# Residual combines moved into the next tile's convolution steps, and one input load per tile in place of eight

**Trace summary.** How to read it: one execution, slowest core, us unless ns; L and a number is a source line. 1 busy time by engine, 2 the same in 40 slices (tenths; PEclk the granted TensorE clock), 3 DMA queues, 4 the chain that set the end, 5 groups by cost and what they waited for, 6 DMA issues and landing times.

```text
span 3744.5 us, 42637 instructions; the slowest of 8 cores (3726.1 to 3744.5 us)
## 1 busy us (share of the span) xinstructions
PE 3567.0 (95%) x16272; PEld 1594.6 (43%) x16272; DVE 1284.0 (34%) x1696; ACT 619.2 (17%) x819; POOL 540.4 (14%) x448
## 2 busy tenths in 40 slices
PE   2899999999989999999989999999998999999997
PEld 0344444443434444444434444444443444444443
DVE  1625443333543322222254322233145232332223
ACT  1253222222114000000102300000100320000000
POOL 3356555554200000000000100000000000000000
PEclk9999999999999999999999999999998999999998
DMA  4458666665433333233233433333223333333332
GB/s 113 135 180 247 195 210 203 202 203 152 147 117 102 124 101 102 101 102 102 90 104 120 125 102 102 102 101 102 84 97 124 102 103 103 102 102 103 103 104 92
DMA packets 197496, 468.44 MB, mean 125 GB/s; under 512 B 14992, under 2 KB 101024, under 8 KB 197296
## 3 DMA queue, kind: packets, MB, share of 16 engines
q1 hardware_dynamic: 170496, 369.15, 32.1%
q0 software_dynamic: 26800, 96.58, 6.9%
HBM read 369.20 MB, written 96.47 MB: 124 GB/s over the span
## 4 chain that ended last, share of the span: by engine, by line
PE 92%; DMA 5%; DVE 2%; POOL 1%; issue 0%; SPq 0%; ACT 0%; DVEq 0%; POOLq 0%; ACTq 0%
PE pg L299 90%; DMA poolA<-xT 3%; PE pg L369 1%; PE pg L363 1%; DVE poolC L87 1%; DMA wl<-wscr 0%; DMA hb<-xT 0%; DVE poolB L87 0%; POOL wl L87 0%; SPq L732 0%; DMA w<-w1T 0%; DMA vecsb<-vecs 0%; DVE msk L87 0%; DVE mxb L87 0%; DVE accb L87 0%
## 5 line engine op out<-in xcount | busy, mean ns | idle before, releaser
L299 PE MATMUL pg<-xnh,wh 128*128 128x512 bf16 x4608 | 1752.7, 380 | 81.9 <-DMA wl<-wscr 50.9
L299 PE MATMUL pg<-xnl,wh 128*128 128x512 bf16 x4608 | 1752.2, 380 | 0.0
L299 PE MATMUL pg<-xnh,wl 128*128 128x512 bf16 x4608 | 1751.9, 380 | 0.0
L87 DVE TENSOR_SCALAR si<-pg,vecsb 128x512 f32<-128x512 f32 x256 | 192.1, 750 | 1670.7 <-PE pg L299 1670.5
L299 PEld LDWEIGHTS pg<-xnh,wh 128*128 128x128 bf16 x4608 | 452.1, 98 | 635.1 <-issue 97.3
L299 PEld LDWEIGHTS pg<-xnh,wl 128*128 128x128 bf16 x4608 | 452.1, 98 | 547.6 <-issue 9.2
L299 PEld LDWEIGHTS pg<-xnl,wh 128*128 128x128 bf16 x4608 | 452.0, 98 | 545.9 <-issue 7.8
L87 ACT ACTIVATE sf<-pg 128x512 f32<-128x512 f32 x256 | 152.9, 597 | 1698.1 <-DVE msk L87 990.1
L87 POOL TENSOR_TENSOR wl<-w,wh 128x1024 bf16<-128x1024 f32 x168 | 368.1, 2191 | 403.0 <-ACT wh L87 390.7
L299 PE MATMUL pg<-xch,wh 128*128 128x512 bf16 x768 | 291.5, 380 | 0.4 <-DMA wl<-wscr 0.4
L299 PE MATMUL pg<-xcl,wh 128*128 128x512 bf16 x768 | 291.4, 379 | 0.0
(11 more groups left out here) (58 smaller groups left out, 965.8 us busy)
## 6 DMA issues: line engine op xcount, KB each, us to landing
wh<-wscr SPq DMA_DIRECT2D x252, 512.0 KB, 4.0
wl<-wscr SPq DMA_DIRECT2D x252, 512.0 KB, 4.9
wscr<-wh POOLq DMA_DIRECT2D x84, 512.0 KB, 7.3
wscr<-wl POOLq DMA_DIRECT2D x84, 512.0 KB, 8.7
w<-selT SPq DMA_DIRECT2D x64, 512.0 KB, 8.7
w<-cmpT SPq DMA_DIRECT2D x64, 512.0 KB, 8.6
w<-w1T SPq DMA_DIRECT2D x16, 512.0 KB, 8.9
hb<-xT POOLq DMA_DIRECT2D x32, 256.0 KB, 6.6
```

What stands on the lines that cost most here:

```text
L87: return fn(*a, **k)
L299: last = tensor.matmul(bank[:, :], wop[:, wcol:wcol + P], xop[:, k * TT:(k + 1) * TT], start=(idx == 0), stop=(idx == 23))
```

**Old kernel.**

| what | value |
|---|---|
| measured times | 3745.89 and 4310.01 us |
| profiled execution, its own time | 3746.45 us |
| span of its slowest core (core 4) | 3744.5 us |
| TensorE matmul busy | 3567.0 us, 95% |
| VectorE busy | 1284.0 us, 34% |
| ScalarE busy | 619.2 us, 17% |
| GpSimd busy | 540.4 us, 14% |
| chain that ended last | PE 92%, DMA 5%, DVE 2%, POOL 1% |
| TensorE waited for the load of `wl` | 51.4 us, 4 times |
| TensorE waited for `hb` (first input) | 56.2 us, once |

**Task.**

```python
xn = layernorm(x)                                  # over 1024 channels
# recurrent branch
gate, xa = split(xn @ w_in.T)                      # 1024 -> 2 x 1024
xc    = causal_conv4(xa) + b_conv                  # per channel, over time
f, i  = split(xc @ w_gates.T + b_gates)
alpha = exp(-8 * softplus(forget_base) * sigmoid(f))
u     = sqrt(1 - alpha**2 + 1e-6) * sigmoid(i) * xc
h[t]  = alpha[t] * h[t-1] + u[t]                   # scan over time
s     = (gelu(gate) * h) @ w_out.T
# selection branch: of 8 candidates per output, the one with the largest logit
logits = (xn @ sel_w.T + sel_b).reshape(..., 1024, 8)
comp   = xn @ comp_w[n].T + comp_b[n]              # n = 0..7
g = silu(comp at argmax(logits))
out = x + s * g
```

**Patch.** After an output projection, the eight combines of a tile are no longer emitted at once. The function is kept in `pending_combines`, and in the next tile combine k is emitted behind convolution step k. The last tile is as before. `emit_xload`, which was one load of 256 KB per channel block, is one load of 2 MB for a whole tile, emitted after the last block of `hb` is free. `emit_EL_a`, which also writes poolC, waits for all stores.

```diff
--- before.py
+++ after.py
@@ -187,6 +187,7 @@
         prev_silu = [None]
         prev_silu_tile = [None]
         scr_dma_tok = {}
+        pending_combines = [None]
 
         @block.vector
         def _(vector):
@@ -331,19 +332,19 @@
             pump_split()
             pump_dma()
 
-            def emit_xload(t, k):
+            def emit_xload(t):
                 t0 = t * TT
-                c.needt(gpsimd, "gp", free_hb[k])
+                for k in range(KC):
+                    c.needt(gpsimd, "gp", free_hb[k])
                 ins = gpsimd.dma_start(
-                    out=hb[:, k * TT:(k + 1) * TT],
-                    in_=xT[k * P:(k + 1) * P, t0:t0 + TT])
+                    out=hb.rearrange("p (k t) -> p k t", t=TT),
+                    in_=xT.rearrange("(k p) t -> p k t", p=P)[:, :, t0:t0 + TT])
                 c.inc(ins, "gx", 16)
 
             def emit_LN(t, preloaded=False):
                 t0 = t * TT
                 if not preloaded:
-                    for k in range(KC):
-                        emit_xload(t, k)
+                    emit_xload(t)
                 xtok = ("gx", c.cnt["gx"])
                 bsum, bsq = next_bank(), next_bank()
                 sum_tok = sq_tok = None
@@ -506,6 +507,10 @@
                             xch[:, k * TT:(k + 1) * TT])
                         xc_rdy = ("ve", c.inc(ins, "ve"))
                         free_C[sl] = xc_rdy
+                        if pending_combines[0] is not None:
+                            pending_combines[0](k)
+                            if k == 7:
+                                pending_combines[0] = None
                 c.needt(scalar, "sc", ce_tok)
                 scan_toks = [None] * KC
                 y_toks = [None] * KC
@@ -542,6 +547,7 @@
                     ins = vector.tensor_tensor(SC2, SFk, SIk, OP.mult)
                     ut_tok = ("ve", c.inc(ins, "ve"))
                     free_sf[k] = ut_tok
+                    c.need(vector, "ve", "go", c.cnt["go"])
                     ins = vector.tensor_tensor(
                         SC3, xch[:, k * TT:(k + 1) * TT],
                         xcl[:, k * TT:(k + 1) * TT], OP.add)
@@ -577,8 +583,8 @@
                         xch[:, k * TT:(k + 1) * TT])
                     y_toks[k] = ("ve", c.inc(ins, "ve"))
                     free_B[sl] = y_toks[k]
-                    if t + 1 < nt:
-                        emit_xload(t + 1, k)
+                    if t + 1 < nt and k == KC - 1:
+                        emit_xload(t + 1)
 
                 g2_order = []
                 for p2 in range(4):
@@ -702,7 +708,8 @@
                 s_toks = [None] * KC
                 combine_done = [False] * 8
 
-                def emit_combine(i):
+                def emit_combine(i, t0=t0, s_toks=s_toks,
+                                 silu_toks=silu_toks):
                     combine_done[i] = True
                     xsl = i % 2
                     c.needt(sync, "sync", free_A[xsl])
@@ -755,10 +762,8 @@
                     if t == nt - 1:
                         emit_combine(m)
 
-                for i in range(8):
-                    if t == nt - 1 and combine_done[i]:
-                        continue
-                    emit_combine(i)
+                if t < nt - 1:
+                    pending_combines[0] = emit_combine
 
             gpsimd.wait_ge(c.h["go"], c.cnt["go"])
             gpsimd.wait_ge(c.h["gx"], c.cnt["gx"])
```

**Estimate beforehand.** TensorE was taken to bound the kernel; cutting the loss from 18 to 15 us at each of three tile changes, about 10 us in all, took 3745.9 us to a forecast of 3737 us, range 3706 to 3768.

**Effect.** About level: a run takes 0.33% less time than it did.

| what | before | after |
|---|---|---|
| median of all timed runs | 3748.66 us | 3741.68 us |
| ratio, 95% interval | 1 | 0.9967 (0.9951 to 0.9982) |
| profiled execution, its own span (slowest core) | 3744.5 us | 3736.1 us |
| TensorE matmul busy | 3567.0 us, 95% | 3572.4 us, 96% |
| TensorE waited for `wl` | 51.4 us, 4 times | 35.6 us, 7 times |

On 3746 us the ratio is worth 12.4 us, with 6.7 to 18.4 us as its interval.

What follows compares the result with a forecast made beforehand.

Steps and rivals of the forecast that it cites:

- the prize: At the three tile changes in the middle, about 55 us lost by TensorE in all, with weight loads behind eight combines.
- a loss of 18 us a tile change: At each middle tile change, 49.5 us off TensorE less 31.2 us filled by loaded weight halves: about 18 us lost.
- 15 us to stay: Loss left at each tile change after the change: about 6 us at the second weight load, another 9 at the third.
- the step of the new loop: One convolution with a combine behind it, waiting for all stores: about 10 us, eight steps 80 us against the stage's 83.
- the landing: In each convolution step, the wait for the combine's store to land before the next convolution: 3.9 us.
- 32, 52, 72 and 82: Microseconds after the stage begins when SyncE issues weight halves, behind stores of combines 2, 4, 6 and 7.
- 6 and 9: Microseconds lost at a tile change because the second and third weight loads land late.
- the single input load changes nothing: Its wait lies 500 us ahead of its use, except at the start, where the same bytes move: no change.
- The way to slower: Stores and weight loads slow each other, a step takes 12 us, 12 us more lost a change: near 3782 us.

**Why the prediction was right: the loss was spread over smaller waits and only in part removed.**

The kernel after is faster by 0.33% (ratio 0.9967, 0.9951 to 0.9982), about 12 us of 3746. I had forecast 3737 us, some 10 us less, and within 2%. My range, 3706 to 3768 us, would have held no change at all too, so the time alone says little for the account; the issue times of the weight loads below say more.

**Main cause.** The weight loads for TensorE and the loads and stores of the residual combines share SyncE's queue, and SyncE doesn't issue a weight load until the store ahead of it may go. Before, eight combines stood ahead at each of three tile changes, and TensorE waited 51.4 us in all. Now one or two combines stand ahead of each weight load, but each is slower, and TensorE waits 35.6 us in seven pieces. That this order is the cause was shown by one edit to the changed kernel: with the combine's transfers issued by GpSimd, the bytes unchanged, the loop slower (10.6 us a step) and the weight loads landing no faster, the wait for weights fell to 1.6 us and the kernel took 3699.5 us, in a single execution. Transfers that slow one another lengthen the loop, and so make the held loads later, but with the order changed they hardly held TensorE at all. The Trainium skill ("DMA: Bandwidth & Descriptors", "Anatomy of one DMA — SWDGE (gpsimd) path") says that DMA engines do not wait on semaphores and that the wait happens on the issuing sequencer before dispatch. The traces agree with this rule: every late weight load goes out 0.43 us after the store ahead of it.

**Right: the prize was three waits, and most of it was not won.** I read a loss of 18 us a tile change from the chain; the waits say 17.1 us (51.4 / 3). I expected 15 us to stay; 11.9 us stayed (35.6 / 3). The gain in waiting was 15.8 us on the slowest cores of the two profiles, 14.8 us as the mean of eight cores (48.0 to 33.2 us), and the time moved by 12.4 us with an interval of 6.7 to 18.4 us. That the 10 us forecast lies so near is partly luck: it is a small difference of two losses, of which the second was 3 us a change too high, and the time moved less than the waiting did, for a reason that is open.

**Mis-sized: the step of the new loop.** My sum for a convolution with its combine was 10 us: passes of 3.9 us, overheads of 0.8, a combine of 1.5 and 3.9 us for a store to land. It measured 9.25 us at the second tile change (9.66 and 9.52 us at the others). The term at fault is the landing: I took it from one row of 3.86 us, and over these seven steps it was 2.9 us (20.6 / 7): 3.0 to 3.9 us where weight loads followed the store, and 2.2 us where none did. So the weight loads were issued 31.6, 49.4, 67.9 and 77.6 us after the stage began (I had said 32, 52, 72 and 82), and the waits behind them were 4.88 and 5.75 us, where I had 6 and 9. The account of which load is late, and which is not, held.

**Right: the single input load changes nothing.** Alone it gave a ratio of 0.9998 (0.9987 to 1.0009). With the combines moved and the input loads left as they were, the ratio was 0.9952 (0.9898 to 1.0007), and TensorE's wait for weights, 29.3 us, was that of the whole change.

**What I did not say: the old place had a second limit, close behind the first.** I gave only the queue as what the old place costs. In the kernel before with GpSimd as the issuer of the combines' transfers, the wait for weights fell to 1.1 us and the time moved hardly at all (0.9971, 0.9942 to 1.0). TensorE then waited 41.1 us for banks. VectorE, which runs in order, was at the combines for 56.4 us before it made the copy that the first evacuation needs, and eight banks last TensorE only 42 us. In the kernel before the combines took 41.9 us, so that the banks would have cost only about 12 us over the three changes (estimate); the rest came with the edit, in about equal parts (estimate, no run separates them) from GpSimd's later issue and from weight loads and combines now moving at the same time. Moving the combines takes this limit away. Freeing the queue alone was worth some 11 us, with an interval that reaches zero, and moving alone some 12 us; with both, the kernel took 3699.5 us, some 46 us less.

**The way to slower did not come up.** It needed steps of 12 us. Transfers did land later: the median landing of a combine's load rose from 3.6 to 5.1 us and of its store from 2.4 to 3.3 us. But the load now lands during a convolution, where nobody waits for it, and a step took 9.3 to 9.7 us.

**What to carry to other kernels.**

When a block of work is moved behind single steps of a pipeline, look at what shares its issue queue and its scratch buffer: the loop through the shared buffer sets a pace, here 9.3 to 9.7 us against 5.2 us of matmuls, and an in-order queue passes it on to loads that have nothing to do with it. Give transfers that wait for compute another issuer than the prefetches that must run ahead. When one such edit moves nothing, look for the wait that has stepped in at the same place, and ask of it whether it was hidden there before or came with the edit: here a limit lay close behind, and the freed loads and the new issuer made it bigger.

**What the runs showed of the hardware that I had not expected.**

- The landing of a combine's transfers went with what moved beside them more than with their issuer. In the old place, at the second tile change, a combine took 5.2 us from SyncE with the weight loads held back, and 7.0 us from GpSimd with the weight loads running beside it. Over a whole execution its load and store landed in 3.6 and 2.4 us (medians) in the first case and in 5.0 and 3.2 us in the second; but from SyncE between weight loads, in the kernel after, it was 5.1 and 3.3 us. What GpSimd adds comes before the issue: it issued a store 0.53 us after VectorE's pass, SyncE 0.03 us. It was still the better issuer for the moved combines, where the kernel took 3699.5 us. The Trainium skill ("DMA: Bandwidth & Descriptors", "Issuing engines are not separate DMA queues") says that initiating on several engines saves only the sequencer's time to initiate, usually small; here the time saved was that of a sequencer held by a wait, 35.6 us down to 1.6 us of TensorE's waiting.
- An input load of 2 MB landed in 13.4 us (median), its eight parts of 256 KB in 6.6 us each; TensorE's wait for the first input was 55.0 us with the one load and 56.2 us with eight.
- For the moved combines, an extra 1.3 to 1.7 us in a step of an eight-step loop was worth about 22 us of TensorE's waiting over three tile changes (35.6 us at 9.3 to 9.7 us a step, 13.1 us at 8.0 to 8.2 us), because each load is late by the sum of the steps before it.
